# Another order for the first half of a fused decoder, on four engines

**Profiler page.** How to read it: one execution, slowest core, us unless ns; L and a number is a source line. 1 busy time by engine, 2 the same in 40 slices (tenths; PEclk the granted TensorE clock), 3 DMA queues, 4 the chain that set the end, 5 groups by cost and what they waited for, 6 DMA issues and landing times.

```text
span 2606.1 us, 74548 instructions
## 1 busy us (share of the span) xinstructions
PE 2430.5 (93%) x32626; PEld 1570.3 (60%) x32626; DVE 1829.6 (70%) x4237; ACT 1354.8 (52%) x2355; POOL 559.5 (21%) x504
## 2 busy tenths in 40 slices
PE   7999999999999985899999999999999999999996
PEld 4666666666666653466566566566565565565654
DVE  4787778888878875566676676676676676676655
ACT  3555555555555542554555555555555555555552
POOL 1232222322322322221121122122122122122010
PEclk9999999999999996999999999999999999999998
DMA  2000000000000000000000000000000000000000
GB/s 75 10 10 14 10 10 10 11 10 10 10 10 14 10 34 21 5 2 10 1 10 10 1 10 10 2 10 10 2 10 10 2 10 9 2 10 9 2 5 10
DMA packets 29268, 28.25 MB, mean 11 GB/s; under 512 B 1288, under 2 KB 26128, under 8 KB 28560
## 3 DMA queue, kind: packets, MB, share of 16 engines
q1 hardware_dynamic: 28944, 23.47, 3.0%
HBM read 19.27 MB, written 4.19 MB: 9 GB/s over the span
## 4 chain that ended last, share of the span: by engine, by line
PE 67%; DVE 26%; ACT 4%; issue 2%; POOL 0%; DMA 0%; SPq 0%; DVEq 0%; POOLq 0%; ACTq 0%
PE pa L839 7%; PE pb L874 5%; PE pa L893 4%; PE pc L810 4%; PE pe L934 4%; PE pc L859 3%; PE pd L885 3%; PE pd L499 3%; PE pa L432 3%; PE pc L436 2%; PE pd L822 2%; PE pb L525 2%; PE pc L471 2%; PE pa L450 2%; PE pc L790 2%; DVE st L1942 2%
## 5 line engine op out<-in xcount | busy, mean ns | idle before, releaser
L1594 POOL TENSOR_TENSOR sq<-kt 128x512 f32<-128x512 f32 x128 | 133.4, 1042 | 666.1 <-ACT kt L1312 491.9
L1501 POOL TENSOR_TENSOR va<-va,small 128x1024 f32<-128x1024 f32 x64 | 121.9, 1904 | 574.4 <-DVE small L1679 574.4
L839 PE MATMUL pa<-wts,vblk 128*128 128x512 f32 x512 | 244.2, 599 | 0.0
L1960 DVE TENSOR_TENSOR st<-pc,small 128x1024 f32<-128x1024 f32 x128 | 155.8, 1217 | 74.5 <-PE pc L859 50.9
L1333 ACT ACTIVATE st<-st,small 128x1024 f32<-128x1024 f32 x128 | 146.7, 1146 | 116.0 <-DVE st L1960 116.0
L2015 DVE SCALAR_TENSOR_TENSOR y<-pe,small,y 128x128 f32<-128x128 f32 x420 | 147.2, 351 | 75.4 <-PE pe L934 62.6
L859 PEld LDWEIGHTS pc<-qt,kt 64*64 64x64 f32 x8192 | 131.1, 134 | 73.6 <-issue 46.4
L1327 ACT ACTIVATE va<-pa 128x1024 f32<-128x1024 f32 x128 | 129.8, 1014 | 67.5 <-PE pa L839 65.5
L874 PE MATMUL pb<-va,st 128*64 128x65 f32 x4096 | 151.6, 225 | 11.9 <-DVE sq L1971 11.4
L839 PEld LDWEIGHTS pa<-wts,vblk 128*128 128x128 f32 x512 | 93.0, 190 | 113.4 <-issue 98.0
L874 PEld LDWEIGHTS pb<-va,st 128*64 128x64 f32 x4096 | 134.2, 137 | 41.3 <-issue 18.9
(11 more groups left out here) (358 smaller groups left out, 5276.7 us busy)
## 6 DMA issues: line engine op xcount, KB each, us to landing
x_in<-x SPq DMA_DIRECT2D x16, 256.0 KB, 2.9
c_in<-ctx_t SPq DMA_DIRECT2D x16, 256.0 KB, 2.7
c_in<-ctx SPq DMA_DIRECT2D x16, 256.0 KB, 3.1
out<-zx SPq DMA_DIRECT2D x15, 256.0 KB, 2.4
wts<-weights_b SPq DMA_DIRECT2D x1, 2048.0 KB
wts<-weights_a SPq DMA_DIRECT2D x1, 1032.0 KB, 7.8
wts<-weights_a SPq DMA_DIRECT2D x1, 1024.0 KB, 9.5
wts<-weights_a SPq DMA_DIRECT2D x1, 961.0 KB
```

What stands on the lines that cost most here:

```text
L839: last = pe.matmul(pa[:, 512 * h:512 * h + 512], kvt[:, b, :], w("yv", 512 * h, 512 * h + 512), start=True, stop=True)
L1960: dve.tensor_tensor(st[:, b % 2, :].rearrange("p (e a n) -> p e a n", e=2, n=S), pc[:, :].rearrange("p (e a n) -> p e a n", e=2, n=S), by_ ...
```

**Timings so far.**

- median of 3 runs: 2612.11 us (2606.55 to 2612.18)
- profiled execution, its time / its span: 2607.93 / 2606.1 us
- TensorE (PE) busy: 2430.5 us, 93%
- VectorE (DVE) busy: 1829.6 us, 70%
- ScalarE (ACT) busy: 1354.8 us, 52%
- GpSimd (POOL) busy: 559.5 us, 21%
- 300 to 600 us: PE, DVE, ACT, POOL busy: 284.25, 242.16, 158.28, 88.28 us, TensorE clock 1.00

**Reference program.**

```python
normed = x * jax.lax.rsqrt(jnp.mean(x * x, axis=-1, keepdims=True) + EPS)
qkv = normed @ W_qkv.T + b_qkv                      # 16 heads of 64
scores = jnp.einsum('bqhd,bkhd->bhqk', q, k)        # causal, 64 tokens a sequence
attn = jax.nn.softmax(scores, axis=-2)              # over the queries
z = jnp.einsum('bhqk,bkhd->bqhd', attn, v)
return z.reshape(*z.shape[:-2], N_HEADS * D_HEAD) @ W_o.T + b_o
...
q = split_heads(query @ Wq + bq)                    # 16 heads of 8
k = split_heads(key @ Wk + bk)
v = split_heads(value @ Wv + bv)
scores = jnp.einsum('bhqd,bhkd->bhqk', q, k) / jnp.sqrt(jnp.float32(HEAD_DIM))
weights = jax.nn.softmax(scores, axis=-1)
attn = jnp.einsum('bhqk,bhkd->bhqd', weights, v)
return attn.transpose(0, 2, 1, 3).reshape(query.shape[0], query.shape[1], D_MODEL) @ Wo + bo
...
x = _layernorm(x + _L0_attn_ref(x, ...), axis=-1)
x = _layernorm(x + _L0_xattn_ref(x, ctx_1024, ctx_1024, ...), axis=-1)
...
```

**Change tried.** The loops of both halves are written out as lists of steps; the steps themselves are the same. In `pass_b` the order is that of the loops. In `pass_a` the order differs on TensorE, ScalarE, VectorE and GpSimd. On TensorE:

```diff
@@ pass_a, tensor @@
-                for p in range(NP):
-                    if a is not None:
-                        queries_keys(p)
-                    if x is not None:
-                        if p == 3:
-                            turn_x1()
-                        if p == 4:
-                            queries_x()
-                        if p == 6:
-                            scores_x(0)
-                for t in range(TILES + 2):
...
-                    if b is not None and t == TILES:
-                        turn_n()
+                if a is not None:
+                    queries_keys(0)
+                    queries_keys(1)
+                    queries_keys(2)
+                    queries_keys(3)
+                    queries_keys(4)
+                if x is not None:
+                    turn_x1()
+                if a is not None:
+                    queries_keys(5)
+                if x is not None:
+                    queries_x()
+                if a is not None:
+                    queries_keys(6)
+                if x is not None:
+                    scores_x(0)
+                if a is not None:
+                    queries_keys(7)
+                    values(0)
+                    scores(0)
+                if x is not None:
+                    turn_x(0)
+                    scores_x(1)
+                if a is not None:
+                    values(1)
+                    scores(1)
+                if x is not None:
+                    attend_x(0)
+                    turn_x(1)
+                if a is not None:
+                    context_keys()
+                if x is not None:
+                    scores_x(2)
+                if a is not None:
+                    attend(0)
+                if x is not None:
+                    attend_x(1)
+                if a is not None:
+                    values(2)
+                if x is not None:
+                    turn_x(2)
+                if a is not None:
+                    scores(2)
+                    attend(1)
+                if x is not None:
+                    scores_x(3)
+                    attend_x(2)
+                if a is not None:
+                    project(0)
+                    values(3)
+                if x is not None:
+                    turn_x(3)
+                if a is not None:
+                    scores(3)
+                    attend(2)
+                if x is not None:
+                    attend_x(3)
+                if a is not None:
+                    context()
+                if x is not None:
+                    turn_zx()
+                if a is not None:
+                    project(1)
+                if x is not None:
+                    project_x()
+                if a is not None:
+                    attend(3)
+                    project(2)
+                if b is not None:
+                    turn_n()
+                if a is not None:
+                    project(3)
 
             pass_a(0, None, None)
             pass_a(1, 0, None)
```

On ScalarE, VectorE and GpSimd, the steps that move:

```diff
@@ pass_a, scalar @@
+                    keep_q(3)
+                if x is not None:
+                    root(x, stat1, 'eps5', lnv, mv, rstd, rstd1)
+                if a is not None:
+                    keep_q(4)
+                if x is not None:
+                    keep_x1t()
+                if a is not None:
+                    keep_q(5)
+                if x is not None:
+                    keep_qx()
...
+                    exps(1)
+                    keep_z(0)
+                if x is not None:
+                    exps_x(2)
+                    keep_px(2)
+                if a is not None:
+                    keep_kx()
+                    keep_z(1)
+                    exps(2)
...
@@ pass_a, vector @@
+                    keep_k(1)
+                    keep_k(2)
+                if x is not None:
+                    norm_apply(x, x1, res, mv, rstd, rstd1, x1_ready)
...
+                    keep_v(1)
+                    sums(0)
+                    shift(1)
+                if x is not None:
+                    keep_zx(0)
+                    shift_x(2)
+                if a is not None:
+                    sums(1)
...
+                    keep_zx(3)
+                    last_peak()
+                if a is not None:
+                    sums(3)
                     keep_vx()
+                if x is not None:
+                    sum_x2()
+                    make_x2()
...
@@ pass_a, gpsimd @@
                     residual()
+                    scale_v(0)
+                    scale_v(1)
+                    scale_v(2)
                 if x is not None:
                     residual_x()
                 if a is not None:
-                    for t in range(TILES):
-                        scale_v(t)
+                    scale_v(3)
+                if x is not None:
+                    ffn_input()
+                if a is not None:
                     bias_vx()
-                if x is not None:
-                    ffn_input()
```

More of the change, by code:

```diff
@@ L935, in experts @@
                               start=True, stop=True).then_inc(e_made.sem, 1)
[L937 to L1026, removed]
@@ new lines, in pass_b @@
+                if m is not None:
+                    keys(0, 0)
+                    queries(m, 1)
+                    keys(0, 1)
+                    turn_q(0)
+                if n is not None and m is not None:
+                    turn_xn()
+                if m is not None:
+                    keys(0, 2)
+                if f is not None:
+                    turn_x5()
+                if m is not None:
+                    keys(0, 3)
+                    turn_q(1)
+                    queries(m, 2)
@@ new lines, in pass_b @@
+                if f is not None:
+                    gate()
+                if m is not None:
+                    keys(0, 4)
+                    queries(m, 3)
+                    keys(0, 5)
+                    key_sums(0, 0)
+                    keys(0, 6)
+                    turn_q(2)
+                if n is not None:
+                    quantised()
+                if m is not None:
+                    keys(0, 7)
+                    turn_q(3)
+                    key_sums(0, 1)
+                    values_y(0)
@@ new lines, in pass_b @@
+                if f is not None:
+                    turn_cw()
+                if m is not None:
+                    turn_sums(0)
+                    scores_y(0)
+                if f is not None:
+                    expert_bias()
+                if m is not None:
+                    values_y(1)
+                if n is not None:
+                    turn_x3()
+                if m is not None:
+                    scores_y(1)
+                if n is not None:
+                    latents_1()
@@ new lines, in pass_b @@
+                if m is not None:
+                    attend_y(0)
+                if f is not None:
+                    experts(0, lat_kept)
+                if m is not None:
+                    values_y(2)
+                    scores_y(2)
+                if n is not None:
+                    values_1()
+                if n is not None and m is None:
+                    turn_cn()
+                if m is not None:
+                    attend_y(1)
+                    turn_z(0)
+                if f is not None:
+                    experts(1, v1_kept)
@@ new lines, in pass_b @@
+                if m is not None:
+                    values_y(3)
+                    scores_y(3)
+                if n is not None:
+                    scores_1()
+                if m is not None:
+                    attend_y(2)
+                    turn_z(1)
+                if f is not None:
+                    experts(2, s1_shifted)
+                if m is not None:
+                    attend_y(3)
+                    turn_z(2)
+                if f is not None:
+                    experts(3, None)
@@ new lines, in pass_b @@
+                if m is not None:
+                    keys(1, 0)
+                    turn_z(3)
+                    keys(1, 1)
+                    keys(1, 2)
+                    keys(1, 3)
+                if n is not None:
+                    turn_p1()
+                if m is not None:
+                    keys(1, 4)
+                    keys(1, 5)
+                    key_sums(1, 0)
+                if f is not None:
+                    experts(4, p1t_ready)
+                if m is not None:
+                    keys(1, 6)
+                    keys(1, 7)
@@ new lines, in pass_b @@
+                if n is not None:
+                    attend_1()
+                if m is not None:
+                    key_sums(1, 1)
+                if f is not None:
+                    experts(5, z1_kept)
+                if m is not None:
+                    values_y(4)
+                if n is not None:
+                    project_1()
+                if m is not None:
+                    turn_sums(1)
```

(375 more changed lines are left out.)

145 lines of the change are left out of this document (18 added, 127 removed).

**Outcome.** Change in run time: +0.53%.

The changed kernel takes 2622.41 us (median of 5 runs, 2620.89 to 2625.58) against 2608.80 us of the kernel before in the same runs: ratio 1.0053, 95% interval 1.0038 to 1.0067. It is slower by 13.6 us. The profiled execution took 2620.89 us, its span is 2619.1 us.

A forecast was written before the change was run, and what follows sets the result against it. TensorE was taken to set the pace in the first half, so only its idle could be won or added to. Gains of 2 us less waits given back net about 0.7 us a round, 15 rounds, 10 us: 2602 us, range 2588 to 2617.

The forecast's parts named there:

- What bounds the stretch: First half: TensorE sets the pace; only its idle, about 3.1 us a round, 47 us at most over fifteen rounds, can be won.
- The tiles: TensorE's tiles: exponential wait gone at tile 1, 0.2 us at tile 2, attention-output wait halved; 2 us won, 1.05 us copy wait added.
- Turning the new tokens: TensorE's turning moves one projection (1.7 us) later, the inverse root before it two copies later; wait 0.7 instead of 0.4 us.
- the 2.07 us of VectorE: VectorE's work on the new tokens after the inverse root, read from the kernel before; expected to come no sooner.
- The later place of the root: ScalarE's inverse root for the new tokens moves two copies later; counted in the wait of 0.7 instead of 0.4 us.
- The way to the other side: VectorE reaches tile 2's shift no earlier, sums and copies filling the gap; 1.35 us added, under 1 us won: 2618 us.

**Why the prediction was wrong.**

The prediction was 2602 us, faster by 10, with a range up to 2617 us; the changed kernel took 2622.4 us, slower by 13.6.

**The main cause** is one step that the prediction's sum left out: GpSimd's bias addition for the context values, moved behind the feed-forward input. In its new place this 2.2 us operation runs when VectorE normalises the new tokens (those of the group that enters cross-attention). VectorE's four operations, 1.12 us when GpSimd is idle, took 3.5 us, and TensorE, which must turn those tokens next, waited 2.1 us a round instead of 0.4. Over 14 rounds the stages of query and key projections, in which this wait falls, grew from 242.2 to 275.1 us. With that step alone put back the changed kernel took 2582.8 us, 40 us less than with it, and the wait was 0.2 us; moved alone in the kernel before, it made that 1.8% slower (2661.9 us).

**What bounds the stretch: right, but for the clock.** The prediction had TensorE's order and its idle time set the pace; what was won, and most of what was lost, show as its waits.

**The tiles: right in place, and in the net.** About 0.95 us a round was forecast: 2 us won, from the waits of turned cross weights for the exponential and of the values for the copied attention output, less 1.05 us of a new wait, of the cross scores for the copy out of PSUM bank `pb` (the row it was taken from shows 1.07). Both terms were too small by about 0.3 us, which cancels: the waits for the exponential went entirely and 2.3 us was won, while the copy costs 1.11 us at tile 1 and another 0.25 us at tile 2 that was not forecast. The stage of tiles, from the first values to the next round's projections, became 14.4 us shorter over 14 rounds, 1.03 us each. Putting the turning of tile 0 ahead of its scores again changed nothing in the time (2623.5 us): it takes away one of the two waits and brings back 0.9 us of the other.

**Turning the new tokens: the step that failed.** The prediction put TensorE's wait ahead of it at 0.7 instead of 0.4 us, with "the 2.07 us of VectorE" as the length of the normalisation; the wait was 2.1 us and the length 3.5. The 2.07 us was no property of those operations. The kernel before has the same four on the old tokens (those that leave cross-attention) at 3.01 us, where the bias addition ran beside them, and at both ends of its first half, with GpSimd out of the way, at 1.1 us. The 2.07 us are these 1.1 us and a wait for a GpSimd multiplication of the feed-forward input: the fourth operation began just after the multiplication had begun, took 1.29 us and ended 0.08 us behind it. The moved GpSimd step was not in the sum at all: in the kernel before GpSimd is busy only 21% of the time, and no engine is seen waiting for its bias addition. The later place of the root, which the prediction took for the cost, is not what hurts: with the root as late as in the change and the bias addition back, the four took 1.5 us and the wait was 0.2 us. At a length of 2.07 us it would have been near 0.8 us by the same account (an estimate: 0.2 and the 0.55 us more), close to the 0.7 forecast; so the lateness seems soundly reckoned, and what failed is the length put into it.

**The clock: not in the prediction.** After the longer wait TensorE's granted clock fell from 2.4 to 1.2 GHz for a while in 8 of 14 rounds (0.72 of full speed on average over 6 us, against 1.00 in the next round), and these projection stages took 20.4 instead of 18.7 us: about 14 us of the 33 us lost there. The longer wait is most of the rest: a stage at full clock grew from 17.1 to 18.7 us, which over 14 rounds is 22 us, less 2.7 us by which one stage of the kernel before was longer. No stage lost its clock with the bias addition back and a wait of 0.2 us.

**The way to the other side** that the prediction gave, 2618 us, comes near the measured time by luck: it had VectorE reach the scores of tile 2 no earlier, so that TensorE's wait behind them would stay, and that wait is gone.

**What the order is worth without that step.** With the bias addition put back the kernel is 28 us faster than before, more than the 10 forecast: over 14 rounds the stages of tiles are 15.4 us shorter and the projection stages 7.0 us, where the normalisation of the new tokens takes 1.5 us instead of 2.1 and TensorE's wait for it 0.2 instead of 0.4; the rest lies outside these rounds.

That a VectorE operation waits for a GpSimd operation it shares no data with is what the Trainium skill states in its page "SBUF — State Buffer", section "Who interferes with whom": the two engines share a pair of memory ports, a tensor-scalar operation of VectorE can run in a mode that takes it, and "Whoever issues first gets the shared pair for the whole instruction". The trace agrees where GpSimd works on two tensors: the VectorE operation begun at 437.07 us in the changed kernel, inside the bias addition, ended 0.08 us behind it, and so it is in all 14 rounds. It does not where GpSimd runs its own tensor-scalar steps: in the kernel before the first operation on the new tokens began inside such a step of 0.80 us, took 0.37 us and ended 0.28 us ahead of it. The runs here show the blocking and what it costs; that the ports are the reason is the page's statement.

**What to carry to other kernels.**

Before moving a step of GpSimd, above all one on two tensors, lay its new place beside the timeline of VectorE: 2.2 us a round in the wrong place cost 40 us of 2622 here, and a busy share of 21% says nothing of it. When one line's operations have different lengths in the same trace (1.1, 2.1 and 3.0 us for four equal ones in the kernel before), take the shortest as their own, and look at what runs beside them for the rest: here it was a collision that a new order can move onto or off the critical wait.

**What the runs showed of the hardware.**

Not all of VectorE was held up. With the bias addition back in its old place the four statistics operations on the old tokens ran inside that very addition and took 0.87 us, the same as in the changed kernel with GpSimd idle. Copies out of PSUM beside the first multiplication of the feed-forward input kept their 0.72 to 0.75 us. Of what ran there, the normalisation, from and to SBUF with scalars, was blocked.

Not every GpSimd operation held it up, either. Beside GpSimd's tensor-scalar steps (0.80 us each) the normalising operations of the kernel before took 0.37 and 0.43 us, against 0.34 us alone; what blocked them to its end were additions and multiplications of two tensors.

A row of such GpSimd operations without gaps lets about one normalising operation through behind each of its own: four of 1.1 us together took 5.0 and 5.2 us when they began inside the row, and ended with it. Starting them earlier inside the row then gains nothing.

TensorE's clock did not follow the length of the wait alone. Waits of 2.1 us ahead of turning the new tokens were followed by a lower clock in 8 of 14 rounds of the changed kernel, and in 6 of 14 with tile 0's turning put back ahead of the scores. Waits of 3.2 us there, with the bias addition moved alone, were followed by one in 10 of 14. With the root and the normalisation early the wait of 3.1 us fell ahead of a key projection instead, and a lower clock came in only 5 of 14. With waits of 0.2 us none came.
